# Cross attention: value products of one key tile at a time, between the row scores

**Profile.** How to read it: one execution, slowest core, us unless ns; L and a number is a source line. 1 busy time by engine, 2 the same in 40 slices (tenths; PEclk the granted TensorE clock), 3 DMA queues, 4 the chain that set the end, 5 groups by cost and what they waited for, 6 DMA issues and landing times. The chain is left out here.

```text
span 1343.3 us, 24821 instructions
## 1 busy us (share of the span) xinstructions
PE 1162.1 (87%) x8379; PEld 697.9 (52%) x8382; DVE 898.8 (67%) x1354; ACT 603.1 (45%) x760; POOL 451.8 (34%) x247
## 2 busy tenths in 40 slices
PE   2889999899989999598787877699999698877998
PEld 1245555455545555244454433488888443554886
DVE  3967777677767772475776657566666516667884
ACT  1066767576756657155331253433566200542333
POOL 3367878687867769000810043000000110000000
PEclk9989999899989999799657987799999799998999
DMA  7865546355545211604120020255444306000000
GB/s 202 202 174 182 156 143 188 114 186 149 164 131 157 56 39 42 262 24 151 66 78 1 0 95 0 94 187 188 164 179 157 126 0 258 2 2 0 1 1 32
DMA packets 78020, 146.29 MB, mean 109 GB/s; under 512 B 10865, under 2 KB 48753, under 8 KB 72305
## 3 DMA queue, kind: packets, MB, share of 16 engines
q1 hardware_dynamic: 75568, 143.80, 33.2%
q10 hardware_dynamic: 2368, 1.31, 0.4%
HBM read 115.19 MB, written 1.05 MB: 87 GB/s over the span
## 5 line engine op out<-in xcount | busy, mean ns | idle before, releaser
L577 DVE TENSOR_REDUCE MX<-ps 128x512 f32 x448 | 293.2, 689 | 106.5 <-PE ps L732 85.3
L500 POOL TENSOR_TENSOR PS<-PR 128x1024 f32<-128x1024 f32 x128 | 302.1, 2374 | 118.4 <-ACT PR L639 98.1
L639 ACT ACTIVATE PR<-ps 128x1024 f32<-128x1024 f32 x256 | 251.8, 1023 | 135.8 <-PE ps L757 113.0
L732 PE MATMUL ps<-KST,QST 96*128 96x512 bf16 (+1 forms) x448 | 161.9, 391 | 20.1 <-issue 7.6
L757 PE MATMUL ps<-QST,KST 128*128 (+1 forms) x1024 | 161.1, 277 | 3.3 <-ACT PR L639 2.7
L770 PE MATMUL ps<-PR,V 128*32 128x256 f32 x2048 | 136.9, 385 | 0.0
L757 PEld LDWEIGHTS ps<-QST,KST 128*128 (+1 forms) x1024 | 99.5, 99 | 51.0 <-issue 9.0
L1933 ACT CAST HIGH<-RAW 128x2048 fp32r<-128x2048 f32 x31 | 59.2, 1910 | 86.6 <-PE ps L1879 51.0
L1998 DVE TENSOR_TENSOR LOW<-RAW,HIGH 128x2048 fp32r<-128x2048 f32 x31 | 71.1, 2292 | 27.5 <-ACT HIGH L1933 27.5
L770 PEld LDWEIGHTS ps<-PR,V 128*32 128x32 f32 x2048 | 54.2, 109 | 64.1 <-issue 37.9
L732 PEld LDWEIGHTS ps<-KST,QST 96*128 (+1 forms) x448 | 44.1, 98 | 83.0 <-issue 48.1
(11 more groups left out here) (378 smaller groups left out, 2090.2 us busy)
## 6 DMA issues: line engine op xcount, KB each, us to landing
KF<-in_ctx_t SPq DMA_DIRECT2D x32, 512.0 KB, 4.0
V<-in_ctx_v SPq DMA_DIRECT2D x64, 256.0 KB, 3.0
RAW<-in_mem_t SPq DMA_DIRECT2D x16, 1024.0 KB, 4.8
RAW<-in_mem SPq DMA_DIRECT2D x16, 1024.0 KB, 4.8
KST<-KHI SPq DMA_DIRECT2D x252, 64.0 KB, 2.2
ABS<-in_ternary SPq DMA_DIRECT2D x24, 512.0 KB, 4.7
KST<-KMID SPq DMA_DIRECT2D x128, 64.0 KB, 2.2
XN<-in_ternary SPq DMA_DIRECT2D x12, 512.0 KB, 3.5
```

Source lines behind the costliest of these rows:

```text
L500: nc.gpsimd.tensor_tensor(PS[:, i, :], PR[:, 2 * (i % 2), :], PR[:, 2 * (i % 2) + 1, :], ALU.add)\
L577: nc.vector.reduce_max(MX[:, j, q, bass.ds(2 * it + blk, 1)], ps[:, ROW_BANK[n], :], AX_X).then_inc(row_maxed, 1)
L639: nc.scalar.activation(PR[:, i % 4, :].rearrange("p (a n) -> p a n", a=2), ps[:, 2 * (i % 2):2 * (i % 2) + 2, :], ACT.Exp).then_inc(probs_ ...
L732: mm = nc.tensor.matmul(ps[:, bank, :], QST[0:SPLIT, bass.ds(g, 1), j, q * P:(q + 1) * P].rearrange("p g t -> p (g t)"), kst[0:SPLIT, j, b ...
```

**Timings so far.**

| | us |
|---|---|
| median of three runs | 1346.22 (1344.88 to 1346.54) |
| the profiled execution, its own time | 1345.03 |
| its span in the profile | 1343.3 |
| TensorE (PE) busy | 1162.1 (87%) |
| VectorE (DVE) busy | 898.8 (67%) |
| ScalarE (ACT) busy | 603.1 (45%) |
| GpSimd (POOL) busy | 451.8 (34%) |
| PE busy from 100 to 200 us | 94.39 of 100 |
| DVE, ACT, POOL busy from 100 to 200 us | 75.68, 66.98, 75.40 |

**Computes.**

```python
x = x + _L0_xattn_ref(_layernorm(x, axis=-1), ctx_2048, ctx_2048)
...
scores = jnp.einsum('bhqd,bhkd->bhqk', qh, kh) / math.sqrt(hd)
qi = jnp.arange(Sq)[:, None] + (Sk - Sq)
ki = jnp.arange(Sk)[None, :]
causal = ki <= qi
scores = jnp.where(causal[None, None], scores, jnp.asarray(MASKED_BIAS, scores.dtype))
attn = jax.nn.softmax(scores, axis=-1)
out = jnp.einsum('bhqk,bhkd->bhqd', attn, vh)
```

**Patch.** In each pair the value products of one tile follow the scores of one tile and a row score, so the order row, scores, row, scores, row, row, values, values, sums becomes row, scores, row, values, row, scores, row, values, sums.

```diff
                     for i in range(2):
                         if has_next:
-                            row_score(KST[1 - half], g + 1, it, 4 * pair + i, masked)
+                            row_score(KST[1 - half], g + 1, it, 4 * pair + 2 * i, masked)
                         scores(KST[half], g, it, 2 * pair + i, masked and pair == 3, first and pair == 0)
-                    if has_next:
-                        for i in range(2, 4):
-                            row_score(KST[1 - half], g + 1, it, 4 * pair + i, masked)
-                    if pair or not start:
-                        if start and pair == 1 and not first:
-                            pe.wait_ge(evacuated, g)
-                        for i in (-2, -1):
-                            use_values(tile + i, (2 * pair + i) % 8, start and pair == 1 and i == -2)
+                        if has_next:
+                            row_score(KST[1 - half], g + 1, it, 4 * pair + 2 * i + 1, masked)
+                        if pair or not start:
+                            if start and pair == 1 and i == 0 and not first:
+                                pe.wait_ge(evacuated, g)
+                            use_values(tile + i - 2, (2 * pair + i - 2) % 8, start and pair == 1 and i == 0)
                     if pair >= 2 or not start:
                         use_sums((g * INNER + it) * 4 + pair - 2, (pair - 2) % 4)
```

**After the run.** Slower: a run takes 2.1% more time than it did.

The kernel after takes 1374.09 us (median of four runs, 1372.30 to 1381.26) against 1345.93 us before: a ratio of 1.0209, 95% interval 1.019 to 1.0228. That is 28 us slower, inside the range of the prediction and near its upper end. The profiled execution took 1374.23 us.

A forecast was written before the change was run, and what follows sets the result against it. The prediction took TensorE to set the pace in the attention loop: +24 us of extra passes, -4.5 us of vanished waits and +2 us at group starts, about +21 us, giving 1367 us, between 1357 and 1375.

The forecast's parts named there:

- TensorE sets the pace: Attention loop: TensorE is busy for 94% of 100 to 200 us; each pair of key tiles takes 3.28 us.
- the passes are the term: Attention loop: each pair goes into 32-column products and out twice, not once; 120 extra passes, +24 us, or +18 us.
- The other way that the prediction named: Around value products: extra time does not repeat, only vanished waits remain; about 1342 us; chance faster by over 0.2%, 0.06.
- The size of a pass: At the borders of 32-column products: 0.08 to 0.09 us going in, 0.11 coming out, about 0.20 us together.
- The waits that vanish: Attention loop: row scores come more evenly, so their waits for VectorE's maxima, 4.5 us in all, may go.
- The wait at a group's start: Group's start: TensorE may wait some 0.3 us more for the sums bank's evacuation in seven groups, +2 us.

**Why the prediction was right, and where its terms were not.**

The measured outcome is 28 us slower, 1374.09 against 1345.93 us. The main cause: TensorE, which paces the attention loop, goes from full-width products (scores) into 32-column products (values and sums) and back twice for each pair of key tiles instead of once. Each such pass costs 0.24 us, and there are 120 more of them: about 29 us. Smaller terms, of both signs, nearly cancel.

- **That TensorE sets the pace, and the passes are the term.** Right. A pair of key tiles went from 3.28 to 3.53 us with the same products and no wait in it. With the value products left together and only the sums put elsewhere, so that there were again two passes in a pair, the kernel took 1368.32 against 1346.82 us. With only the row scores moved, and one pass left, it took 1345.59 us, the same as before. The other way that the prediction named, that the time around the value products does not repeat (a late semaphore, a weight load that the new order hides), is ruled out by this: the added time stands at every border, with no wait there. With the value products in bf16 at the same width, the intervals at the border stayed (0.31 us for a row score ahead of them, 0.23 ahead of scores), so it is not the change between bf16 and f32.
- **The size of a pass.** The prediction took 0.20 us, 0.09 going in and 0.11 coming out, 24 us in all. It is 0.24 us, 29 us. The 0.11 was read behind sums that followed other 32-column products. Behind a group of eight value records alone the way out shows 0.57 - 0.43 = 0.14 us (a group of eight that follows other 32-column products and is followed by some takes 0.43).
- **The waits that vanish.** The prediction counted 4.5 us of waits for the row maxima. They went, and 3.2 us of waits for exponentials with them, 7.7 us. The reason given was half of one: it named the more even order of the row scores, but with that order alone the 4.5 us stayed. With a pair as slow as after (the sums alone moved) and the old order 4.0 us stayed. They went only where both came together.
- **The wait at a group's start** for the evacuation of the sums bank was foreseen at 0.3 us more for each of seven groups, 2 us. The trace shows 1.0 us in two of them, 2.1 us in all, and at most 0.3 us in the others. That the total came out right was luck: the size in a group was not.
- **What the prediction left out: the end of a group** (a group is the work on four heads of one batch entry, 16 pairs). From the last scores of a group to the turned row maxima, which the next group needs, the chain through the other engines takes 4.33 us before and 4.32 us after, whatever TensorE does meanwhile. TensorE had more work to put there before: 0.33 us of a row score with its mask and 0.44 us of a value product now stand ahead of the last scores, and the wait grows from 1.07 to 1.83 us per group, 5.3 us over seven groups. The eighth adds 0.4 us in a wait for GpSimd. With the last pair of each group alone put back in the old order, the kernel took 1365.24 us instead of 1374.09, and the wait was 1.10 us again.

The terms as measured: 29 - 7.7 + 2.1 + 5.3 + 0.4 = about 29 us, against 28.2 in the medians. That it comes out so close is in part luck: between the two profiled executions the attention loop, from the first turned maxima to the last sums, grew by 30.3 us (470.9 to 501.2), and TensorE's granted clock in it, 0.96 against 0.97, has a part in that. After, a group with the lower clock level behind its turned maxima took 63.38 us, against 62.64 for one without it. How much of this repeats from execution to execution was not tried. The prediction's +21 us was low by the pass (5 us) and by the group's end (5 us), less the further waits that went (3 us). That it stayed inside its range rests on these misses being small and in part opposite.

What a pass spends its time on is seen only in part. The timeline of weight loads (PEld) before:

```profile
204.88 0.10 PEld L732 LDWEIGHTS ps<-KST,QST 96*128 x1
206.16 0.59 PEld L770 LDWEIGHTS ps<-PR,V 128*32 128x32 f32 x16 [0.42 <-issue]
207.60 0.10 PEld L732 LDWEIGHTS ps<-KST,QST 96*128 x1 [0.41 <-issue]
```

Between full-width products a load of 0.10 us begins 0.10 us ahead of its matmul (204.88, matmul at 204.98) and is hidden. At a border it begins with its matmul (206.16 and 206.17; 207.60 and 207.60), after 0.4 us in which the load side stood still. So at least the weight load of the first product lies open at each border. The Trainium skill, "TensorEngine Tiling (Array Packing)", Key Properties under Tiling Modes, says that a change of the tiling mode drains TensorE. The trace agrees in that each such change costs time: 0.09 us in and 0.11 to 0.14 us out. How much of it is the drain and how much the open load was not tried.

**What to carry to other kernels.**

Count the changes between full-width and column-tiled products on TensorE as work, and read their price from the intervals between starts: here 0.24 us for each way in and out, as much as a 512-column product. Keep column-tiled products together, values and sums alike, whatever their type. And keep work that nothing waits for behind the last product that starts a long chain on other engines. Here 0.77 us of such work, moved ahead of it, came back as 0.76 us more of waiting per group; a row score alone moved so (0.33 us) was made up for by smaller waits elsewhere and cost nothing that the time shows.

**What the runs showed of the hardware that was not expected.**

At a group's end VectorE's cast of 8 elements per partition took 1.72 us before and 2.31 us after; the cast ahead of the first group, in the kernel before, took 0.19 us. VectorE before, then GpSimd before (timelines):

```profile
310.22 1.72 DVE L589 CAST MT<-M 128x8 bf16<-128x8 f32 x1
```

```profile
309.55 2.36 POOL L500 TENSOR_TENSOR PS<-PR 128x1024 f32<-128x1024 f32 x1 [1.10 <-ACT PR L639]
```

The same two after:

```profile
325.93 2.31 DVE L589 CAST MT<-M 128x8 bf16<-128x8 f32 x1
```

```profile
325.85 2.35 POOL L500 TENSOR_TENSOR PS<-PR 128x1024 f32<-128x1024 f32 x1 [2.56 <-PE ps L780]
```

In both the cast ends within 0.04 us of GpSimd's addition (311.94 and 311.91; 328.24 and 328.20), and within 0.05 us at every group's end in both traces: it seems to wait for it. The cast ahead of the first group can be compared without and with GpSimd at work. Before, it ran when GpSimd's last operation had ended at 66.43; after, inside one that ran from 65.91 to 68.03:

```profile
64.31 2.12 POOL L485 TENSOR_TENSOR KMID<-KF,KHI 128x1024 bf16<-128x1024 f32 x1
66.80 0.19 DVE L589 CAST MT<-M 128x8 bf16<-128x8 f32 x1
```

```profile
65.91 2.12 POOL L485 TENSOR_TENSOR KMID<-KF,KHI 128x1024 bf16<-128x1024 f32 x1
66.72 1.35 DVE L589 CAST MT<-M 128x8 bf16<-128x8 f32 x1
```

The second again ends with GpSimd's operation (68.07 and 68.03). That would also be why the chain behind a group's last scores has one length in both kernels: the addition starts 1.65 us behind the last score in both (307.90 to 309.55, 324.20 to 325.85), 0.24 to 0.25 us behind the end of those scores' exponentials, and the cast ends with it. The Trainium skill, "SBUF — State Buffer", Who interferes with whom, says that a cast of VectorE can contend with GpSimd for a shared port, and that the one that comes second stands still until the first is done; these traces agree with it. No run took the addition at a group's end away, so that it sets the length of that chain is read from the traces and not shown by an experiment.
